# Attention and feed-forward layer on 8 cores: rounding in four steps, sums of weights behind exponentials, transfers issued by SyncE, a signal for each key sum, four token pairs at first

**Trace summary.** One profiled execution on the slowest core, in us unless ns is written; L12 is line 12 of the kernel. 1 busy time (PEld: TensorE's weight loads), 2 busy tenths in 40 slices (PEclk: granted clock), 3 DMA queues, 4 the chain that ended last, 5 costly groups with the idle time before them and its releaser, 6 DMA issues.

```text
span 2738.6 us, 38963 instructions; the slowest of 8 cores (2708.0 to 2738.6 us)
## 1 busy us (share of the span) xinstructions
PE 2386.5 (87%) x10468; PEld 1030.3 (38%) x10468; DVE 1649.7 (60%) x3507; ACT 1151.2 (42%) x2194; POOL 665.3 (24%) x647
## 2 busy tenths in 40 slices
PE   4599999999999998778988888888997869999998
PEld 2244344434344343333433333333443324444443
DVE  5346666666666655444466665666553567777775
ACT  2345555555555545444432323323333334444443
POOL 1233333333333332222322222222231000000000
PEclk9799999999999999898998888888998979999999
DMA  5827778777777779988676666666567544333332
GB/s 176 223 54 189 188 186 179 183 189 187 187 180 182 189 161 249 201 208 190 156 172 157 156 162 163 165 158 156 118 127 142 145 98 80 85 82 78 77 66 65
DMA packets 731815, 418.38 MB, mean 153 GB/s; under 512 B 651728, under 2 KB 651728, under 8 KB 727120
## 3 DMA queue, kind: packets, MB, share of 16 engines
q1 hardware_dynamic: 672640, 272.72, 47.3%
q10 hardware_dynamic: 57168, 138.44, 15.6%
q0 software_dynamic: 1792, 4.73, 0.8%
HBM read 201.86 MB, written 56.62 MB: 94 GB/s over the span
## 4 chain that ended last, share of the span: by engine, by line
PE 35%; DVE 20%; issue 16%; ACT 15%; DMA 6%; ACTq 5%; DVEq 1%; SPq 1%; POOL 1%; POOLq 0%
PE bank L477 16%; PE bank L492 12%; ACT vr L1092 5%; DMA pt<-pbuf 5%; ACT pbuf L1145 3%; PE bank L566 3%; PE bank L555 2%; DVE cm L881 2%; DVE s L900 2%; DVE mh L752 2%; ACTq L1103 2%; DVE hh L985 2%; ACT hq L1299 2%; ACTq L1097 2%; DVE wo L801 2%
## 5 line engine op out<-in xcount | busy, mean ns | idle before, releaser
L492 PE MATMUL bank<-vr,pt 128*128 128x512 f16 x4096 | 991.7, 386 | 78.5 <-DMA pt<-pbuf 78.2
L477 PE MATMUL bank<-kb,qs 128*128 128x512 f16 x2048 | 566.2, 402 | 107.1 <-ACT bank L1190 100.5
L492 PEld LDWEIGHTS bank<-vr,pt 128*128 128x128 f16 x4096 | 404.2, 99 | 586.5 <-issue 125.5
L736 DVE SCALAR_TENSOR_TENSOR z<-z,al,bank 128x512 f32<-128x512 f32 x480 | 354.9, 745 | 303.7 <-PE bank L492 293.9
L1145 ACT ACTIVATE pbuf<-bank,nb,kcol 128x512 f16<-128x512 f32 x256 | 199.6, 780 | 715.7 <-DVE nb L757 715.7
L477 PE MATMUL bank<-tb,qs 128*128 128x512 f16 x1536 | 422.4, 400 | 48.3 <-DVE cm L847 48.1
L365 POOL TENSOR_TENSOR tb<-kb 128x512 f16<-128x512 f16 x128 | 148.4, 1159 | 1177.7 <-DMA kb<-vr 1156.5
L477 PEld LDWEIGHTS bank<-kb,qs 128*128 128x128 f16 x2048 | 203.1, 102 | 398.2 <-issue 199.9
L477 PEld LDWEIGHTS bank<-tb,qs 128*128 128x128 f16 x1536 | 152.7, 102 | 264.8 <-issue 115.6
L555 PE MATMUL bank<-w1a,xqt 128*128 128x512 fp8e4 x896 | 219.9, 386 | 34.7 <-DVE h L978 22.3
L1212 ACT COPY sc<-bank 128x512 f32<-128x512 f32 x128 | 75.1, 587 | 398.5 <-PE bank L477 289.9
(11 more groups left out here) (134 smaller groups left out, 2279.3 us busy)
## 6 DMA issues: line engine op xcount, KB each, us to landing
xb<-x_in ACTq DMA_DIRECT2D x108, 512.0 KB, 4.6
xn_scr<-vr ACTq DMA_DIRECT2D x128, 256.0 KB, 2.5
vr<-xn_scr ACTq DMA_DIRECT2D x128, 256.0 KB, 3.4
wstream<-w1t SPq DMA_DIRECT2D x32, 1024.0 KB, 6.8
wstream<-w2t SPq DMA_DIRECT2D x32, 1024.0 KB, 6.8
xb<-x_in SPq DMA_DIRECT2D x20, 512.0 KB, 5.2
w_scr<-wo SPq DMA_DIRECT2D x32, 256.0 KB, 6.7
xr<-x_in SPq DMA_DIRECT2D x16, 512.0 KB, 4.6
```

What stands on the lines that cost most here:

```text
L477: mm = eng.matmul(out[:], qs[:, p, slot, i, :], src(i), start=(first and i == 0), stop=(i == 3), skip_group_check=True)
L492: mm = eng.matmul(ZB[b][:], pt[:, a, s % 2, kt, :], vt(kap, kt // 4)[:, half * 512:half * 512 + 512], start=(kt == 0), stop=(kt == 7))
L736: eng.scalar_tensor_tensor(out=dst, in0=dst, scalar=al[:, a, s % 2:s % 2 + 1], in1=ZB[b][:], op0=ALU.mult, op1=ALU.add).then_inc(d_z, 1)
```

**Timings so far.**

| what | us |
|---|---|
| time, median of 3 runs | 2750.28 (2743.8 to 2956.81) |
| the profiled execution: its time | 2740.13 |
| the profiled execution: its span on the slowest core | 2738.6 |
| TensorE busy (share of the span) | 2386.5 (87%) |
| VectorE busy | 1649.7 (60%) |
| ScalarE busy | 1151.2 (42%) |
| GpSimd busy | 665.3 (24%) |

**Reference program.**

```python
def bitlinear(x, W, b):                      # W1: 4096 x 1024, W2: 1024 x 4096
    w_scale = clip(mean(abs(W)), 1e-5)
    Wq = clip(round(W / w_scale), -1, 1) * w_scale
    x_scale = clip(max(abs(x), axis=-1), 1e-5)
    xq = clip(round(x * (127 / x_scale)), -128, 127) * (x_scale / 127)
    return einsum('bnd,hd->bnh', xq, Wq) + b

def attn(x, Wq, bq, Wk, bk, Wv, bv):         # x: 1 x 16384 x 1024
    q, k, v = x @ Wq.T + bq, x @ Wk.T + bk, x @ Wv.T + bv
    return softmax(q @ k.T / 32) @ v

x = x + layernorm(attn(layernorm(x)))
x = x + layernorm(bitlinear(gelu(bitlinear(layernorm(x), W1, b1)), W2, b2))
```

**Change tried.** Rounding a tile of weights is split in four operations of half the width, three at the start of a step and one behind the first maximum. The sums of absolute weights run from step 60 over 26 steps instead of over 16, most of them behind the last exponential of a step; rounding starts at step 87 instead of 80. GpSimd issues the stream of weights, and SyncE the loads and stores of tokens and of zn, which ScalarE issued before. Each of the four sums of keys signals by itself. At the start ScalarE makes both casts of weights, VectorE only the maxima, the four first token pairs have buffers of their own, and the normalisation of a query tile at the end of a half is taken in two parts.

```diff
-SUM0 = 61
-QNT0 = 80
+SUM0 = 60
+WSC = 85
+QNT0 = 87
...
+def sum_slot(n):
+
+    return SUM0 + 4 * n // 5
...
+def sums_of(s):
+
+    return [n for n in range(32) if sum_slot(n) == s]
...
-                                      op=ALU.subtract).then_inc(pool, c.up())
-                    eng.wait_ge(pool, c.n)
+                                      op=ALU.subtract).then_inc(g_t, 1)
+                    eng.wait_ge(g_t, 4 * kap + 1)
                     eng.tensor_tensor(out=tt[:, 1, :, lo], in0=kk[:, 4:8, hi],
...
+                    if s == SUM0 - 1:
+                        eng.wait_ge(a_norm, 2 * NKX)
+                        stream(0)
+                        stream(1)
+                    for n in sums_of(s):
+                        if n < 30:
+                            eng.wait_ge(a_ws, n + 1)
+                            stream(n + 2)
+                    if s == WSC:
+                        eng.wait_ge(a_ws, 32)
+                        stream(32)
+                        stream(33)
+                    if QNT0 <= s < QNT0 + 30:
+                        eng.wait_ge(d_wo, s - QNT0 + 1)
+                        stream(s - QNT0 + 34)
...
                     if p == 0:
-                        eng.wait_ge(g_t, 4 * (g + 1))
+                        for i in range(4):
+                            eng.wait_ge(s_k[i], 32 * (g + 1))
...
+                    if p == 0:
+                        eng.wait_ge(g_t, 16 * g + 13)
                     strip(D, p, 4, lambda i: tt[:, 0, i, :], True).then_inc(p_m5, 1)
...
-                for i in range(8):
+                def chunk_max(i):
+
                     eng.wait_ge(s_w[i % 4], 32 * (i // 4 + 1))
                     k = (2 * i) % 8
-                    eng.tensor_copy(out=wk_bf[:, i, :], in_=wst[:, k, :]).then_inc(dve, c.up())
                     eng.reduce_max(out=rmx[:, 1, i:i + 1], in_=wst[:, k, :], axis=AX,
                                    apply_absolute_value=True).then_inc(dve, c.up())
                     eng.reduce_max(out=rmx[:, 0, i:i + 1], in_=wst[:, k + 1, :], axis=AX,
-                                   apply_absolute_value=True).then_inc(dve, c.up())
-                    eng.wait_ge(dve, c.n)
-                    eng.sem_inc(d_cast, 1)
+                                   apply_absolute_value=True).then_inc(d_cast, 1)
+
...
+                    if step == 0:
+                        eng.wait_ge(s_ws[n % 2], 16 * (n // 2 + 1))
+                        if i >= 2:
+                            eng.wait_ge(s_wo[i % 2], 16 * (i // 2))
+                    h_ = slice((step // 2) * 1024, (step // 2) * 1024 + 1024)
+                    if step % 2 == 0:
+                        eng.tensor_scalar(out=out[:, h_], in0=src[:, h_],
+                                          scalar1=wsc[:, 4 + o:5 + o],
+                                          scalar2=None, op0=ALU.is_lt,
+                                          saturate=False).then_inc(dve, c.up())
+                    else:
+                        eng.wait_ge(dve, c.n)
+                        ins = eng.scalar_tensor_tensor(out=out[:, h_], in0=src[:, h_],
+                                                       scalar=wsc[:, 2 + o:3 + o],
+                                                       in1=out[:, h_], op0=ALU.is_gt,
+                                                       op1=ALU.subtract, saturate=False)
+                        if step == 3:
+                            ins.then_inc(d_wo, 1)
+                        else:
+                            ins.then_inc(dve, c.up())
...
+                    weights = QNT0 <= s < QNT0 + 32
+                    if weights:
+                        for step in range(3):
+                            quantise(s - QNT0, step)
...
                     eng.reduce_max(out=cm[:, 0, 0:1], in_=A[:], axis=AX).then_inc(dve, c.up())
+                    if weights:
+                        quantise(s - QNT0, 3)
...
                     eng.wait_ge(s_w[i % 4], 32 * (i // 4 + 1))
+                    eng.copy(out=wk_bf[:, i, :], in_=wst[:, (2 * i) % 8, :]).then_inc(a_cast, 1)
                     eng.copy(out=wq_bf[:, i, :], in_=wst[:, (2 * i) % 8 + 1, :]).then_inc(a_cast, 1)
...
                     if 8 <= kap < NKX:
                         norm(kap)
-                        if kap + 2 < NKX:
-                            load_x(kap + 2)
-                    elif NKX <= kap < NK:
-                        q = kap % 2
-                        eng.wait_ge(p_pv, pv_done(kap - VR))
-                        if kap - VR < NKX:
-                            eng.wait_ge(s_xst[q], 32 * ((kap - VR) // 2 + 1))
-                        eng.wait_ge(s_xst[q], 32 * ((kap - NKX) // 2 + 1))
-                        for b in range(2):
-                            eng.dma_start(out=vt(kap, b),
-                                          in_=xn_scr[token_tile(kap, b)]).then_inc(s_v[q], 16)
+                    for n in sums_of(s)[:-1]:
+                        absolute(n)
                     eng.wait_ge(p_m6, s + 1)
                     if s:
                         eng.wait_ge(d_c12, s)
                     eng.copy(out=sc[:, 0, :], in_=B[:]).then_inc(a_t2, 1)
-                    if SUM0 <= s < SUM0 + 16:
-                        for i in range(2):
-                            n = 2 * (s - SUM0) + i
-                            eng.wait_ge(s_ws[n % 2], 16 * (n // 2 + 1))
-                            eng.activation(out=wstream[:, n % 2, :], in_=wstream[:, n % 2, :],
-                                           func=AF.Abs,
-                                           accum_out=wsum[:, n:n + 1]).then_inc(a_ws, 1)
...
                     exponential(s, 0, 0)
                     exponential(s, 0, 1)
                     alpha(s, 0)
+                    for n in sums_of(s)[-1:]:
+                        absolute(n)
...
+                for kap in range(4):
+                    load_x(kap)
                 for kap in range(8):
                     eng.wait_ge(a_norm, 2 * kap + 2)
+                    if kap < 2:
+                        load_x(kap + 4)
                     turn(kap)
-                    load_x(kap + 2)
+                    if kap >= 4:
+                        load_x(kap + 2)
...
+                    kap = s + 4
+                    if 8 <= kap < NK:
+                        g = kap // 4
+                        if kap >= NKX:
+                            eng.wait_ge(s_v[kap % 2], 32 * ((kap - NKX) // 2 + 1))
+                        if kap % 4 == 0:
+                            eng.wait_ge(p_m4, 4 * (g - 1))
+                        turn(kap)
+                    kap = s + 5
+                    if NKX <= kap < NK:
+                        load_v(kap)
...
-                        for i in range(16):
+                    if s >= 124:
+                        for i in range(4 * (s - 124), 4 * (s - 124) + 4):
...
+                    if 8 <= kap < NKX:
+                        eng.wait_ge(a_norm, 2 * kap + 2)
+                        if kap + 2 < NKX:
+                            load_x(kap + 2)
+                        store_x(kap)
                     turn_p(s, 0)
```

More of the change, by code:

```diff
@@ L140, in build_program @@
         fl = at("fl", [P, 2, 16], F32)
-        fc = at("fc", [P, 2, 3], F32)
+        fc = at("fc", [P, 2, 1], F32)
+        fs = at("fs", [P, 2], F32)
         wsum = at("wsum", [P, 34], F32)
@@ L171, in build_program, with xs, x_here @@
         tb = [tb0, tb1]
+        xk = [at(f"xk{i}", [P, 2, E], F32, offset=o + 16384)
+              for i, o in enumerate((r_k0, r_k1))]
+        def xs(kap, b):
+            return xk[kap - 2][:, b, :] if kap in (2, 3) else xb[:, kap % 2, b, :]
+        def x_here(kap):
+            if kap in (2, 3):
+                return s_xk[kap - 2], 32
+            return s_x[kap % 2], 32 * max(1, kap // 2)
         wst = at("wst", [P, 8, E], F32, offset=r_v + 8192)
@@ L245, in build_program @@
         s_x = [sem(f"s_x{i}") for i in range(2)]
+        s_xk = [sem(f"s_xk{i}") for i in range(2)]
         d_var = sem("d_var")
@@ L377, in sums, with stream @@
                                       op=ALU.subtract).then_inc(g_t, 1)
+                def stream(n):
+                    i = n % 32
+                    if i < 16:
+                        src = w1t[i // 2 * P:(i // 2 + 1) * P, i % 2 * 2048:i % 2 * 2048 + 2048]
+                        dst = wstream[:, n % 2, :]
+                    else:
+                        r0 = (i - 16) * 2 * P
+                        src = w2t[r0:r0 + 2 * P, :].rearrange("(a p) m -> p a m", a=2)
+                        dst = wstream[:, n % 2, :].rearrange("p (a m) -> p a m", a=2)
+                    eng.dma_start(out=dst, in_=src).then_inc(s_ws[n % 2], 16)
                 for kap in range(8):
@@ L611, in _ @@
                     eng.reduce_max(out=rmx[:, 0, i:i + 1], in_=wst[:, k + 1, :], axis=AX,
-                                   apply_absolute_value=True).then_inc(dve, c.up())
-                    eng.wait_ge(dve, c.n)
```

(154 more changed lines are left out.)

88 lines of the change are left out of this document (26 added, 62 removed).

**Estimate beforehand.** The prediction took TensorE to bound the steps, though not evenly. Its terms, 118 + 55 + 30 + 20 + 15 = 238 us, brought 2750 down to 2512 us, range 2455 to 2610.

**After the run.** The edit saved 3.3% of the run time.

The changed kernel takes 2655.8 us (median of 4 runs) against 2747.0; the ratio is 0.9668, interval 0.9627 to 0.9709. It is faster by 3.3%, where 8.6% was forecast. Some runs of every kernel were disturbed, so medians mix two kinds; the ratios here leave the disturbed runs out.

A forecast was written before the change was run, and what follows sets the result against it.

The forecast's parts named there:

- The steady first-half steps: Steady first-half steps: up to 0.9 us of TensorE time lost each; DMA issues moved to SyncE give 0.5 x 59 = 30 us.
- The term for the DMA issues: Steady first-half steps: ScalarE's third copy stands behind four DMA issues; moving these to SyncE gives 0.5 us a step, 30 us.
- Rounding in four operations: Steps with rounding: nearly all rounding hidden where VectorE idles; 32 steps fall from 17.8 to about 14.1 us, 118 us.
- Sums of absolute weights: Steps summing weights: 18.7 us against 14.2, 72 us over 16 steps; thinned over 26 steps they give back about 55.
- Opening and end: Opening, where TensorE works only 29 of the first 60 us, gives about 20 us; end of the steps about 15.
- The way to no gain: SyncE's queue: transposes of probabilities 3 us late over 128 steps lose 384 us, giving 2896 us; slower by over 2%: 0.03.

**Why the prediction was wrong.**

The kernel was forecast at 2512 us, range 2455 to 2610, and took 2655.8. The direction was right, the time 144 us too low.

- **The steady first-half steps: the step that failed.** The forecast was that these steps, held by ScalarE's copy behind its DMA issues, would give 0.5 x 59 = 30 us once SyncE issued the transfers. They lost 85 us, 14.2 to 15.8 us a step. The main cause is that the change issues the transposes of a pair of keys at the start of the next step instead of at the end of the one before. GpSimd then starts its four key sums (4.6 us) just when VectorE hands it the variance of a token pair, and the 0.7 us power of that variance, which stands behind the sums, comes 4.0 us late; VectorE waits for it ahead of the second maximum, and the exponentials behind that maximum release the next transposes. That closes a loop, a chain of waits that comes back to its start after one step. With the power put ahead of the sums and nothing else changed, the step fell from 15.8 to 13.8 us and the whole from a ratio of 0.9668 to 0.9222 (0.917 to 0.9275), some 2533 us; with the transposes of keys back at their old place instead, the step was 13.5 us and the ratio 0.9175 (0.9122 to 0.9228), some 2520 us. Both lie in the forecast range. The prediction priced the transfers that left ScalarE and did not look at where the transposes beside them went.
- **The term for the DMA issues.** Its direction was right and its size was hidden. With the power first, token issues on SyncE instead of ScalarE took the step from 15.6 to 13.8 us; in the old order of the transposes the step went from 14.2 before to 13.5, that is 0.8 us and not 0.5, with the other parts of the change in it.
- **Rounding in four operations.** Forecast: 17.8 to 14.1 us a step, 118 us. Measured: 17.8 to 14.7 on the slowest core, 102 us; 14.1 to 14.4 on the other seven cores. The granted clock went from 0.88 (1500 to 1900 us before) to 0.98. The part ahead of the first maximum took 1.38 + 2 x 0.85 = 3.1 us and not 2.5, but VectorE's idle time took the work up, as forecast: ahead of the two maxima of a step where the work was put it had idled some 2.4 us each before (56.5 us in 23 steps and 52.3 in 22) and idled 1.5 us in all over the 32 steps after. What kept the slowest core above the forecast is at least in part a new wait of TensorE for the transposes of probabilities, 35.9 us in these 32 steps (20 to 30 us on the other seven cores).
- **Sums of absolute weights.** This term was mis-sized too. The steps 59 to 119 together gave 129 us where rounding and sums were to give 118 + 55 = 173; with 102 for the rounding, 27 of the 55 are left for the sums. The forecast put all of what steps took above 14.2 us while weights were summed down to the sums. Four of those steps, 62 to 66, stayed at 19.1 us with the sums thinned out, so some 20 us of it have another source: VectorE was busy 50.9 of 77 us there, with the query sums and the normalised output of the first half among its work. That these set the 19.1 us was not tested.
- **Opening and end** gave 22 and 20 us where 20 and 15 were forecast.
- **The way to no gain,** transposes of probabilities falling 3 us a step behind the token transfers in SyncE's one queue, did not come. TensorE waited more for these transposes than before, though: in 600 us of steady steps 32.7 us against 2.8, and 27.7 with the power first. With the transposes of keys back at their old place it was 6.2 us, with all transfers still in that queue.

The sum of the forecast was 238 us. With the transposes of keys back, the profile shows 19 + 43 + 145 + 19 = 226 us (opening, steps 0 to 59, 59 to 119, end), where the changed kernel gave 22 - 85 + 129 + 20 = 86. Of these 140 us 128 lie in the steps 0 to 59, where the loop ran; with only the power put first it was 108. The 16 us in steps 59 to 119 have nothing to do with the loop: both kernels do the same there, and their eight cores took 878 to 903 us in one trace and 873 to 885 in the other. That the sum comes near the forecast is partly luck, since the issues gave more than their term and the sums of weights less.

**What to carry to other kernels.**

When a change moves an issue, write down for each engine what now stands directly before what, and follow each small operation on a side engine to the one that waits for it. An engine that is busy a quarter of the time can set the step, if a short operation that others need stands in its order behind a long one that can wait: put the short one first. A step that grew while TensorE, VectorE and ScalarE all have idle time points to a loop; a chain of waits that comes back to its first line after one step names it, and one small change of order tests it.

**What the runs showed that I had not expected.**

The move of the key transposes alone, from the end of a step to the start of the next, made the kernel before 6.6% slower, 14.2 to 17.8 us a step, nearly twice the 1.7 to 2.0 us that the loop cost in the changed kernel. In that kernel ScalarE still issues the token transfers, and right behind the key transposes. Two things are longer there. The issue of the two token loads on ScalarE took 0.97 us in the kernel before, some 5 us after SyncE's issue of the key transposes had ended, and 1.75 us with the move, mostly some 0.3 us after it (medians of 42 and 33 steps); ScalarE's copy stands 2.9 us behind its issues instead of 2.0. And the key sums began later behind the issue of their transposes, in the kernel before with that move:

```profile
717.18 2.60 SPq L1328 DMA_TRANSPOSE kb<-vr  x2
```

```profile
724.17 1.16 POOL L365 TENSOR_TENSOR tb<-kb 128x512 f16<-128x512 f16 x1 [12.63 <-DMA kb<-vr]
```

That is 724.17 - 719.78 = 4.4 us from the end of the issue. In the changed kernel, where the token transfers stand behind the transposes in one queue, it is 709.01 - 707.04 = 2.0 us:

```profile
704.39 2.65 SPq L1395 DMA_TRANSPOSE kb<-vr  x2
```

Over the steps from 350 to 950 us the median is 3.8 us with the move, 2.1 in the kernel before and 2.0 in the changed kernel. With nothing changed in the changed kernel but that ScalarE issues the token transfers, it is 3.5 us. SyncE's own token transfers follow the transposes just as closely (at 707.14 in the changed kernel) and do not hold the sums up. So what delays the key transposes is that the token transfers come from ScalarE at that moment; by what means is open. The Trainium skill, "DMA: Bandwidth & Descriptors", section "Issuing engines are not separate DMA queues", says that issuing from several engines saves only the issuing time, usually small beside the transfer. The runs agree that a second issuing engine brought nothing. The issuing time still counts where the issuing engine has other work behind it: with the power first, ScalarE's copy stood 2.8 us behind its issues, TensorE waited 1.5 us a step for it, and the step was 15.6 us against 13.8 with the issues on SyncE.
